# Two PSUM tiles for the attention products, one for the turned rows, and the final maxima picked by TensorE

## The edit

In `attention_pass` p_g becomes one tile and p_l two, taken in turn; multiply(n) waits for m_ready of group n-2 instead of n-1. In `attention_layer` the 50 masked maxima are replaced: VectorE marks, in row b of `stands` (one partition for each strip), the last tile of strip b; TensorE turns `stands` and `run`, VectorE copies both out of PSUM, and TensorE multiplies them, so that each node gets `run` at its strip's last tile; a second product of the marks with ones tells whether the strip has tiles at all.

```diff
-        p_g = [ph.ps(f"p_g{u}", [P, GS]) for u in range(2)]
-        p_l = ph.ps("p_l", [P, GS])
+        p_g = ph.ps("p_g", [P, GS])
+        p_l = [ph.ps(f"p_l{u}", [P, GS]) for u in range(2)]
...
-                    most = nc.vector.tensor_tensor_reduce(out=low[:, u % 2, tile], in0=p_l[:, tile], in1=pen[:, u % 2, tile],
+                    most = nc.vector.tensor_tensor_reduce(out=low[:, u % 2, tile], in0=p_l[u % 2][:, tile], in1=pen[:, u % 2, tile],
...
-                nc.scalar.copy(gt[:, u % 2], p_g[u % 2][:]).then_inc(gt_ready, 1)
+                nc.scalar.copy(gt[:, u % 2], p_g[:]).then_inc(gt_ready, 1)
...
-                    last = nc.tensor.matmul(p_l[:, tile], hts[:, u % 2, k, :], gt[:, u % 2, tile], start=True, stop=True)
+                    last = nc.tensor.matmul(p_l[u % 2][:, tile], hts[:, u % 2, k, :], gt[:, u % 2, tile], start=True, stop=True)
...
-                if before >= 1:
-
-                    pe.wait_ge(m_ready, nth(*behind(i, u, -1)))
+                if before >= 2:
+
+                    pe.wait_ge(m_ready, nth(*behind(i, u, -2)))
...
+            @block.tensor
+            def _(pe):
+                pe.wait_ge(stood, 2)
+                for k, side in enumerate("DS"):
+                    for q, (t, n) in enumerate(TR):
+                        nc.tensor.transpose(p_run[k][0:n, q, :], run[side][:, 1 + t:1 + t + n], C.ident[:])
+                        turn = nc.tensor.transpose(p_stands[0:n, k, q, :], stands[0:NT, k, t:t + n], C.ident[0:NT, 0:NT])
+                turn.then_inc(turned, 1)
+                pe.wait_ge(straight, 1)
+                for k in range(2):
+                    for q, (t, n) in enumerate(TR):
+                        nc.tensor.matmul(p_most[:, k, :], run_t[0:n, k, q, :], stands_t[0:n, k, q, :], start=(q == 0), stop=(q == 3))
+                    for q, (t, n) in enumerate(TR):
+                        pick = nc.tensor.matmul(p_any[:, k, :], C.ones[0:n, :], stands_t[0:n, k, q, :], start=(q == 0), stop=(q == 3))
+                pick.then_inc(picked, 1)
...
                 for k, side in enumerate("DS"):
-                    for b_ in range(NT):
-                        V.ts(low[:], C.nt[side][:], float(b_), ALU.not_equal, -4.0 * BIG, ALU.mult)
-                        V.link(nc.vector.tensor_tensor_reduce(out=low[:], in0=low[:], in1=run[side][:, 1:T + 1], scale=1.0,
-                                                              scalar=-BIG, op0=ALU.add, op1=ALU.max,
-                                                              accum_out=m[:, k, b_:b_ + 1]))
-
+                    V.link(nc.vector.memset(last[:, T - 1:T], 1.0))
+                    V.ts(last[:, 0:T - 1], cont[side][:, 1:T], 0.0, ALU.not_equal)
+                    nc.vector.scalar_tensor_tensor(stands[:, k], C.nt[side][:], C.iota_col[:], last[:], ALU.is_equal,
+                                                   ALU.mult).then_inc(stood, 1)
+                    dve.wait_ge(stood, k + 1)
+                dve.wait_ge(turned, 1)
+                V.link(nc.vector.tensor_copy(stands_t[:, :, 0:3], p_stands[:, :, 0:3]))
+                V.link(nc.vector.tensor_copy(stands_t[0:TR[3][1], :, 3], p_stands[0:TR[3][1], :, 3]))
+                for k in range(2):
+                    V.link(nc.vector.tensor_copy(run_t[:, k, 0:3], p_run[k][:, 0:3]))
+                    V.link(nc.vector.tensor_copy(run_t[0:TR[3][1], k, 3], p_run[k][0:TR[3][1], 3]))
+                nc.vector.memset(last[:, 0:1], 0.0).then_inc(straight, 1)
+                dve.wait_ge(picked, 1)
+                V.ts(m[:], p_any[:], BIG, ALU.mult, -BIG, ALU.add)
+                V.tt(m[:], m[:], p_most[:], ALU.add)
```

More of the change, by code:

```diff
@@ L1291, in turn_rows @@
                 for k in range(G):
-                    last = nc.tensor.transpose(p_g[u % 2][:, k * P:(k + 1) * P], g[:, u, k, 0:F], C.ident[:])
+                    last = nc.tensor.transpose(p_g[:, k * P:(k + 1) * P], g[:, u, k, 0:F], C.ident[:])
                 last.then_inc(turned, 1)
@@ L2069, in attention_layer @@
             den = ph.sb("den", [P, NT])
-            low = ph.sb("low", [P, T])
+            last = ph.sb("last", [P, T])
+            stands = ph.sb("stands", [P, 2, T])
+            run_t = ph.sb("run_t", [P, 2, 4, P])
+            stands_t = ph.sb("stands_t", [P, 2, 4, NT])
+            p_run = [ph.ps(f"p_run{k}", [P, 4, P]) for k in range(2)]
+            p_stands = ph.ps("p_stands", [P, 2, 4, NT])
+            p_most = ph.ps("p_most", [P, 2, NT])
+            p_any = ph.ps("p_any", [P, 2, NT])
+            stood, turned, straight, picked = (ph.sem(v) for v in ("stood", "turned", "straight", "picked"))
             m = ph.sb("m", [P, 2, NT])
```

## The computation

```python
def _L2_gnn_ref(node_attr, edge_attr, edge_index, W, b):
    two_edge = jnp.concatenate(jnp.split(edge_attr, 2, axis=-1), axis=0)
    out_idx = jnp.concatenate([receivers, senders], axis=0)
    logits = jnp.sum(two_edge * node_attr[out_idx], axis=1, keepdims=True) / scale
    seg_max = jax.ops.segment_max(logits, out_idx, num_segments=N)
    ex = jnp.exp(logits - seg_max[out_idx])
    denom = jax.ops.segment_sum(ex, out_idx, num_segments=N)
    attn = ex / denom[out_idx]
    agg = jax.ops.segment_sum(two_edge * attn, out_idx, num_segments=N)
    return jnp.concatenate([agg, node_attr], axis=1) @ W + b
```

## Baseline

| | us |
|---|---|
| median of 3 runs | 6442.14 |
| lowest and highest | 6439.19, 6449.53 |
| the profiled execution, its own time | 6450.52 |
| span of the profiled execution | 6448.7 |
| pass D, about | 4956 to 5318 |
| pass S, about | 5328 to 5694 |
| final maxima | 5694.9 to 5747.3 |

### One profiled run, no edit

How to read it: one execution, slowest core, us unless ns; L and a number is a source line. 1 busy time by engine, 2 the same in 40 slices (tenths; PEclk the granted TensorE clock), 3 DMA queues, 4 the chain that set the end, 5 groups by cost and what they waited for, 6 DMA issues and landing times. The chain is left out here.

```text
span 6448.7 us, 88107 instructions
## 1 busy us (share of the span) xinstructions
PE 3350.8 (52%) x20820; PEld 2500.4 (39%) x20821; DVE 3708.4 (58%) x13503; ACT 1198.0 (19%) x3916; POOL 3098.7 (48%) x3167
## 2 busy tenths in 40 slices
PE   1000110016662666356638877968964988942333
PEld 0000010004442555345525544545554777732333
DVE  9200830049994777667777437337354888875444
ACT  0000000005551111011100000000003988930000
POOL 2777177726761777367730550541571000005775
PEclk9999999988886555555558888878987999975555
DMA  7000000006662333243327677657742434401112
GB/s 291 3 3 3 22 3 3 3 12 175 191 185 85 78 77 77 28 84 78 77 45 134 140 156 136 151 131 144 170 110 59 114 100 119 114 23 47 49 50 45
DMA packets 942678, 567.18 MB, mean 88 GB/s; under 512 B 598770, under 2 KB 873436, under 8 KB 938460
## 3 DMA queue, kind: packets, MB, share of 16 engines
q1 hardware_dynamic: 841820, 405.86, 24.7%
q0 software_dynamic: 100608, 158.42, 11.6%
HBM read 384.62 MB, written 179.43 MB: 87 GB/s over the span
## 5 line engine op out<-in xcount | busy, mean ns | idle before, releaser
L796 POOL DMA_INDIRECT fild_g<-table,fild_ring x416 | 427.6, 1028 | 1102.5 <-ACT fild_ring L810 978.7
L235 POOL DMA_INDIRECT recordsS<-sortS_rS,sortS_addrS x416 | 425.4, 1023 | 262.9 <-DVE sortS_addrS L276 136.5
L796 POOL DMA_INDIRECT gatAp_g<-table_heads,gatAp_ring x416 | 429.3, 1032 | 246.3 <-issue 123.7
L796 POOL DMA_INDIRECT gatBp_g<-table_head,gatBp_ring x416 | 411.6, 990 | 237.8 <-issue 122.8
L235 POOL DMA_INDIRECT recordsD<-sortD_rD,sortD_addrD x392 | 401.1, 1023 | 221.8 <-issue 119.1
L860 PE MATMUL fild_ps<-fild_g,fild_oh 128*128 128x128 f32 x832 | 213.2, 438 | 396.0 <-DMA fild_g<-table,fild_ring 267.4
L756 PE MATMUL pairs_p_b<-pairs_blk,pairs_oh 128*128 128x256 f16 x1024 | 294.1, 313 | 177.0 <-DVE pairs_oh L743 134.7
L860 PEld LDWEIGHTS fild_ps<-fild_g,fild_oh 128*128 128x128 f32 x832 | 185.2, 327 | 423.9 <-DVE fild_oh L912 198.0
L154 POOL DMA_INDIRECT gcn0e_held_attr<-in_edge_attr,recD x184 | 178.8, 971 | 354.1 <-POOLq L86 262.2
L771 ACT CAST pairs_blk<-pairs_p_b 128x512 f16<-128x512 f32 x512 | 285.2, 587 | 219.0 <-PE pairs_p_b L758 160.8
L154 POOL DMA_INDIRECT gcn2e_held_attr<-in_edge_attr,indexS x184 | 178.9, 972 | 281.2 <-POOLq L86 189.5
(11 more groups left out here) (656 smaller groups left out, 10465.5 us busy)
## 6 DMA issues: line engine op xcount, KB each, us to landing
gcnw_strip<-pairs SPq DMA_DIRECT2D x150, 800.0 KB, 6.5
pairs<-pairs_blk SPq DMA_DIRECT2D x768, 64.0 KB
pairs<-sortD_blank SPq DMA_DIRECT2D x27, 1600.0 KB, 38.0
attD_g<-attrD SPq DMA_DIRECT2D x104, 256.0 KB, 3.6
attS_g<-attrS SPq DMA_DIRECT2D x104, 256.0 KB, 3.6
pairs<-pairs_blk POOLq DMA_DIRECT2D x256, 64.0 KB, 2.3
attrD<-pairs_held_attr SPq DMA_DIRECT2D x56, 256.0 KB, 2.5
gatAp_rowb<-locD SPq DMA_DIRECT2D x104, 128.0 KB, 3.0
```

The source lines that it names most:

```text
L235: pool.indirect_dma_start(self.rec_dram, bass.IndirectOffsetOnAxis(ap=self.addr[:, c:c + 1], axis=0), self.r[:, c, :], None, bounds_check= ...
L796: pool.indirect_dma_start(rows(u, k), None, table, bass.IndirectOffsetOnAxis(ap=ring[:, u, k:k + 1], axis=0)).then_inc(gathered[u], 16)
```

## On the chip

The kernel now needs 0.7% less time.

| | before | after |
|---|---|---|
| median of four runs, us | 6445.34 | 6400.66 |
| lowest and highest | 6439.19, 6449.53 | 6398.56, 6402.91 |
| profiled execution, span | 6448.7 | 6401.1 |

The ratio is 0.993, 95% interval 0.9918 to 0.9942: 44.7 us by the medians, 47.6 by the spans of the two profiled executions. The forecast was 6395, range 6384 to 6408, with 47.3 us to be gained.

What follows compares the result with a forecast made beforehand. Quick steps were held by VectorE's wait for the products, the final maxima by VectorE alone. Savings of 38.8 + 8.5 = 47.3 us, from the median of 6442.1, gave 6395 us, range 6384 to 6408.

Steps and rivals of the forecast that it cites:

- Term 2: In the two passes: waiting for m_ready two groups back shortens quick steps; 8.5 us gained, at most 9.7.
- the two-step circle: In the passes: df, weights, sums, turned weights, products two groups on, reductions, df; lets two quick steps shrink by 0.23 us.
- The margin that I allowed for the product behind the attention: Behind the final step: 1.4 us for each product batch that changes clock level, two batches either way.
- Term 1: Final maxima: 52.3 us removed, a 13.5 us chain added, 38.8 us saved; ends 34.8 and 43.
- the dearer chain: Rival, final step: picking chain costs 20 us or more, gain 32 or less, time 6402 to 6408; chance 0.1.
- the price of the picks: Final step: 16 f32 products as 32 passes at 0.13 us, half clock; 4.5 us including 0.3 until VectorE sees the end.
- The second product tile gains little: Rival, passes: TensorE's two-step circle or instruction stream replaces the wait; gain 0 to 4 us, time 6399 to 6403; chance 0.22.
- The rule that I quoted for it: Passes: a kernel where a second PSUM buffer gave no further gain; by it the passes gain zero, time 6403.
- the faster cases: Whole kernel: all cases but slower and unknown, faster by more than about 0.2% (13 us); total chance given as 0.96.

Runs made afterwards that it cites:

- e3: The changed kernel with both new product tiles and the single turned-rows tile, but multiply(n) waits for m_ready of group n-1 as before; median 6414.48 us, ratio 0.9953.
- e1: The kernel before with only the passes changed, the final step still the 50 masked maxima; median 6437.67 us beside 6443.14, ratio 0.999.
- e4: The changed kernel with each add to a strip's sum over its last column only, leaving out 128 columns; median of two executions 6385.51 us, ratio 0.9911.
- e2: The kernel before with only the final maxima changed, the passes as before; median 6412.63 us beside 6443.14, ratio 0.9965.
- r1: The changed kernel run once more without an edit of its own; median 6408.61 us beside 6450.01 for the kernel before, ratio 0.9933.
- e5: The changed kernel with 24 spare transposes ahead of the final step's own and 20 between its transposes and the picks; one execution, 6395.62 us.
- e6: The changed kernel with the final step reordered: run turned before the marks, ScalarE copying it, one ones product for both sides; median 6396.89 us, ratio 0.9916.
- e7: The changed kernel with VectorE loading strip numbers of two groups at once in every second step; median 6414.29 us beside 6446.35, ratio 0.9945.

## Review

### Why the prediction was right, and where it was off

**What bounds a pass.** Right. The wait for m_ready was the link that held the quick steps; e3 keeps everything but the later wait and has the old steps, e1 has the new ones.

**Term 2.** Forecast 8.5, bound 9.7 from four waits of 0.11 us in each turn. The loop's steps gave 9.9 (e1 and the changed kernel alike): the four quick steps fell from 3.35 to 3.25, and the one at 77 ns fell by 0.02. So the bound was met and slightly passed, and the 1.2 us that I took off it for TensorE's instruction stream were not needed: with the wait fulfilled early, the products follow the turned weights with no pause, as the earlier trace rows had shown.

**The next limit.** Right: the two-step circle was put at two quick steps less 0.23, that is 3.24, and VectorE's own step at the same. In e4, with VectorE lighter, quick steps stop at 3.23.

**What I had not in the sum.** 12.8 us came up to the final step, 2.9 more than 9.9. In the kernel before, the granted clock fell at 5316.6, while the last two groups' sums of pass D were still to be done; in the changed one only when they were done:

```profile
5317.00:5320.00 3.00, 2.18 (x10) 1.81 (x10) 1.40 (x4) 0.58 (x1) 0.00 (x0) 0.50 0.00 0
```

```profile
5311.00:5314.00 3.00, 2.18 (x17) 1.97 (x18) 1.66 (x5) 0.59 (x1) 0.00 (x0) 1.00 0.03 5
```

The first is of the kernel before, 3.1 us behind its last df, the second of the changed one, 2.2 us behind. From this df to the last add pass D took 9.1 us there and 7.3 here: 1.8 us. e3, with the old steps, had 7.3 too, so this is not the later wait but where the clock falls at the pass's end. Why it falls earlier stays open: pass D took 9.1 and 9.3 us in the two traces with the old tiles (before and e2), at most 7.3 in all eleven with the new ones, but pass S took 7.3 with either, so the tiles may have a part in it or it may be chance. Another 1.2 us is in the first eight steps of pass S: 26.6 us before, 25.4 in the changed kernel. That is chance: e2, with the old passes, had 25.6, and r1, the changed kernel a second time, 26.3. I had a term for neither. The margin that I allowed for the product behind the attention (1.4 us for a batch) belonged to the passes' ends as well; the product itself took 2.0 us more here, and 52.5 us in r1 beside 54.1.

**Term 1.** The mechanism was right, the size was 4.8 us too good: forecast 38.8, measured 34.0, just outside the end of 34.8 that I gave. By the sign that I had set for it, more than 5 us between the memset and the end of the picks, the dearer chain came true in kind: it was 7.9. The step that failed is the price of the picks. I took 0.13 us for a pass at half clock, "a pass has the full 128-column weight load but a fifth of the stream"; the trace has 0.24, more than for 128 columns in the transposes (0.22), and above the end of 0.22 that I had for it. Picks 7.92 instead of 4.5, so 3.4 us. e5 splits it: 3.4 us of the 7.92 are the half clock, and at full clock the pass still costs 0.14, so that what I took for the half level is the price at the full one. The other part is the transposes, 4.92 instead of 3.5: the eight of the marks were not cheaper, because a pair of one of `run` and one of the marks took 0.63 us, where by e6 the two take 0.22 and 0.11 among their own kind. Marks (2.44 for 2.4), copies (2.54 for 2.6, though my terms for them add up to 2.5) and the last two instructions (0.49 for 0.5) came as priced.

**The rivals.** "The second product tile gains little" fell with e1 and e3. The rule that I quoted for it from the Trainium skill ("TensorE: Matmul & The Clock Gate", section "HAM oscillation — how this bites in real kernels") does not carry over: here the tile allowed a later wait, and the old one held the circle, by 0.08 us at each start of the products (0.33 us behind df instead of 0.41). "The picking chain is dearer" was about half true, 18.3 us instead of 20 or more. The clock stayed at 1.00 in the loops of both passes. (The chances that I gave to the faster cases add up to 0.97, not 0.96.)

**The total.** The two misses, 4.8 less in the final step and 4.3 more up to it, nearly cancel: 47.6 us by the profiled executions, 47.3 forecast. That the total came so close is luck. What the later wait and the new final step are shown to give is 9.9 + 34.0 = 43.9 us; by the medians it was 44.7 and, on the chip of r1, 41.4, where its median of 6408.61 lies just above my range. The forecast's median of 6395 started from 6442.14; with a fourth run of before it was 6445.34, so part of the 5.7 us between 6395 and 6400.66 lies in the medians themselves.

### What to carry to other kernels

Read how long the bound engine's semaphore instruction takes when there is nothing to wait for, and subtract it from what it takes in the loop: 158 - 49 ns, four times in eight steps, gave 9.7 us where 9.9 were measured, while busy shares of 85 to 91% gave nothing. Then look for the next circle, over two steps where engines work on different groups, since it says how much of a relief is kept (3.25 to 3.23 us in e4, while VectorE had become 0.5 us lighter). And a short chain of hand-overs on a TensorE that has been idle should be priced at the half clock, from rows of the same kind of matmul: a narrower one is not cheaper, and what counts is how many passes stand in the chain (e6 took eight of them and the waiting out of it, 18.3 to 10.6 us).

### What the runs showed of the hardware

- f32 products of 25 columns with a full 128 by 128 weight load: passes 0.24 us apart at half clock (the changed kernel), 0.14 at full (e5); of 50 columns hardly more (2.11 us for eight in e6, 2.03 with 25). With 128 columns in the passes they stand 0.11 apart at full clock.
- A large and a small f32 transpose in turn took 0.63 us a pair at half clock (the changed kernel); by themselves four large ones took 0.87 us and eight small ones 0.91 (e6).
- VectorE's register load of 4 numbers takes 343 ns (the changed kernel), of 8 numbers 598 (e7). A semaphore instruction of VectorE with nothing to wait for takes 49 to 50 ns.
- Transposes alone brought the clock to the full level: in e5 TensorE did nothing but f32 transposes from 5678.2 to 5688.1, and the granted clock read 0.57 in the window to 5682 and 1.00 from there until the picks had begun. The Trainium skill ("TensorE: Matmul & The Clock Gate", section "Part 4: PE-mode transpose") says that the full clock doesn't engage for transposes; the measurement differs from it here, and decides.
